# The last tile, the covariance and Newton's iteration moved into the stream's block, with the covariance blocks summed in PSUM

**Profiler page.** The page is one execution under the profiler, slowest core; times in us unless marked ns, Lnnn a source line. Parts: engine busy times, 40 slices in busy tenths (PEclk is TensorE's granted clock), DMA queues, the critical chain, the costliest instruction groups (busy, mean ns, idle before and its releaser), DMA issues. The chain is left out here.

```text
span 2617.1 us, 36721 instructions
## 1 busy us (share of the span) xinstructions
PE 2509.4 (96%) x11139; PEld 1887.7 (72%) x11139; DVE 1965.7 (75%) x2634; ACT 1708.7 (65%) x2963; POOL 1369.2 (52%) x1160
## 2 busy tenths in 40 slices
PE   5999999999999999999999999999999985999998
PEld 3677777777777777777777777777777763888887
DVE  7678787878787878787878787878787753566665
ACT  4676767676767676767676767677766740555555
POOL 3465666666666666666666666666665550111111
PEclk8999999999999999999999999999999995999999
DMA  2444444454545454545454545454544443899995
GB/s 88 122 130 130 130 127 134 123 138 118 143 115 144 112 144 115 145 113 145 115 140 118 142 117 143 115 143 117 142 119 107 120 121 129 291 356 354 356 356 212
DMA packets 192459, 407.48 MB, mean 156 GB/s; under 512 B 89376, under 2 KB 93856, under 8 KB 192288
## 3 DMA queue, kind: packets, MB, share of 16 engines
q1 hardware_dynamic: 155424, 271.20, 32.8%
q0 software_dynamic: 36864, 134.23, 20.1%
HBM read 201.66 MB, written 134.22 MB: 128 GB/s over the span
## 5 line engine op out<-in xcount | busy, mean ns | idle before, releaser
L643 ACT ACTIVATE e_val<-ps_st 128x512 f32<-128x512 f32 x1024 | 594.3, 596 | 368.1 <-PE ps_st L532 366.7
L635 ACT ACTIVATE dump<-ps_scores,neg_max 128x1024 bf16<-128x1024 f32 x512 | 570.1, 1113 | 249.9 <-DVE neg_max L756 247.3
L756 DVE TENSOR_REDUCE neg_max<-ps_scores 128x1 fp32r<-128x1024 f32 x512 | 624.5, 1220 | 107.6 <-PE ps_scores L495 105.4
L908 POOL TENSOR_TENSOR e_lo<-e_val,e_hi 128x512 fp32r<-128x512 f32 x256 | 330.1, 1290 | 394.8 <-ACT e_hi L652 239.9
L561 PE MATMUL ps_oy<-e_val,g_val 128*128 128x512 f32 x1024 | 524.2, 593 | 0.0
L532 PE MATMUL ps_st<-theta,phi 97*128 97x512 f32 x1024 | 470.6, 460 | 7.6 <-PEq L944 3.7
L495 PE MATMUL ps_scores<-phi,theta 96*128 96x512 f32 x1024 | 390.4, 463 | 17.8 <-DVE g_pool L724 11.6
L903 POOL CAST e_hi<-e_val 128x512 fp32r<-128x512 f32 x384 | 263.7, 687 | 255.5 <-ACT e_val L643 145.5
L890 POOL TENSOR_TENSOR x_lo<-x_raw,x_hi 128x1024 fp32r<-128x1024 f32 x126 | 314.1, 2493 | 85.2 <-ACT x_hi L610 85.2
L920 POOL TENSOR_TENSOR y_split<-y_val,y_split 128x1024 fp32r<-128x1024 f32 x127 | 310.8, 2447 | 90.1 <-DVE y_split L816 90.1
L495 PEld LDWEIGHTS ps_scores<-phi,theta 96*128 96x128 f32 x1024 | 190.5, 192 | 160.6 <-issue 122.7
(11 more groups left out here) (175 smaller groups left out, 4761.1 us busy)
## 6 DMA issues: line engine op xcount, KB each, us to landing
x_raw<-in_xT SPq DMA_DIRECT2D x128, 512.0 KB, 5.6
x_nat<-in_xN SPq DMA_DIRECT2D x128, 512.0 KB, 5.1
y_sum<-y_val POOLq DMA_DIRECT2D x128, 512.0 KB, 5.5
y_spill<-y_val SPq DMA_DIRECT2D x127, 512.0 KB, 3.4
theta<-y_spill SPq DMA_DIRECT2D x64, 512.0 KB, 6.4
y_split<-y_spill SPq DMA_DIRECT2D x64, 512.0 KB, 6.4
out<-y_val POOLq DMA_DIRECT2D x64, 512.0 KB, 6.1
out<-x_nat POOLq DMA_DIRECT2D x64, 512.0 KB, 6.0
```

The source lines that it names most:

```text
L635: act.activation(dump[:, k % 2, :], half_of("chunk", k), ACT.Exp, bias=neg_max[:, t % TURNS, j:j + 1].bitcast(F32), accum_out=total[:, t % ...
L643: act.activation(e_val[:, q % RING, :], ps_st[:, q % 2, :], ACT.Exp).then_inc(s_e, 1)
L756: dve.tensor_reduce(neg_max[:, t % TURNS, j:j + 1], half_of("chunk", k), AX.X, ALU.max, negate=True).then_inc(s_max, 1)
L908: pool.tensor_tensor(e_lo[:, splits(q) % SPLIT_RING, :], e_val[:, q % RING, :], e_hi[:, splits(q) % SPLIT_RING, :].bitcast(F32), ALU.subtr ...
```

**Starting point.**

| | before |
|---|---|
| measured time, median of 3 runs | 2620.99 us |
| the profiled execution: its own time / the span of its trace | 2618.81 us / 2617.1 us |
| TensorE matmul (PE) busy | 2509.4 us, 96% |
| VectorE (DVE) busy | 1965.7 us, 75% |
| ScalarE (ACT) busy | 1708.7 us, 65% |
| GpSimd (POOL) busy | 1369.2 us, 52% |
| last attention matmul of the stream begins | 2145.15 us |
| first matmul of the whitening begins | 2229.96 us |

**Task.**

```python
theta, phi, g = x @ w_theta, maxpool2x2(x @ w_phi), maxpool2x2(x @ w_g)   # per image, 16 images of 64x64x256
y = sigma * (softmax(theta @ phi.T) @ g) @ w_out + x
# whitening over all images
f  = y_flat - mean(y_flat)                    # 256 channels x n, n = 16*64*64
ff = (1 - EPS) * (f @ f.T / (n - 1)) + EPS * eye(256)
L  = cholesky(ff, lower=True)
out = gamma * (inv(L) @ f) + beta
```

**Change tried.** The block of the stream no longer ends with the last tile. Its output is rounded, projected, split and multiplied in halves, ScalarE taking the high parts. The last tile isn't added to `y_sum`; TensorE sums its columns directly. Two constant matrices (`eps_ident`, `minus_total`) let TensorE sum the four terms of each covariance block in one PSUM bank, after which one instruction of VectorE scales it. Newton's turn issues the product for `wT` first, with a semaphore of its own, and the check of convergence is taken apart and moved. Four block ends, the barrier after the stream and the one after `newton` are gone.

```diff
-                    project_out(tiles - 1, 0)
-                    project_out(tiles - 1, 1)
+                    last = tiles - 1
+                    acc, room = (ps_scores[:, (len(items) + k) % 2, :] for k in range(2))
+                    pe.transpose(ps_st[:, 1, 0:P], below[:, :], ident[:, :]).then_inc(p_below, 1)
+                    project_out(last, 0)
+                    project_out(last, 1)
...
+                    moments_of(pe, acc, (last - 1) % Y_RING, True)
+                    for half in range(2):
+                        pe.wait_ge(f_ylo, half + 1)
+                        done = moments_of(pe, acc, last % Y_RING, False, half)
+                    done.then_inc(f_mom, 1)
+                    pe.wait_ge(s_ysum, 16 * last)
+                    for j in range(NC):
+                        pe.matmul(ps_st[0:1, 0, 0:C], ones[:, 0:1], y_sum[:, j, :], start=(j == 0), stop=False)
+                    for j in range(NC):
+                        sums = pe.matmul(ps_st[0:1, 0, 0:C], ones[:, 0:1], y_val[:, last % 3, j, :], start=False,
+                                         stop=(j == NC - 1))
+                    sums.then_inc(f_sum, 1)
+                    summary_tensor(pe, acc, room)
...
-                    round_o(tiles - 1)
-                    split_o(tiles - 1)
-                    residual(tiles - 1, 0)
-                    residual(tiles - 1, 1)
-                    split_y(tiles - 1)
-                    split_y_lo(tiles - 1)
+                    for half in range(2):
+                        cols = slice(half * C, (half + 1) * C)
+                        dve.tensor_copy(o_hi[:, last % 2, cols], ps_oy[:, last % 2, cols]).then_inc(f_ohi, 1)
+                        dve.wait_ge(f_ohi, half + 1)
+                        dve.tensor_tensor(o_lo[:, last % 2, cols], ps_oy[:, last % 2, cols],
+                                          o_hi[:, last % 2, cols].bitcast(F32), ALU.subtract).then_inc(f_olo, 1)
+                    dve.tensor_scalar(eps_ident, ident[:, :], WHITEN_EPS, None, ALU.mult).then_inc(f_eps, 1)
+                    dve.tensor_scalar(minus_total, ident[:, :], -float(TOTAL), None, ALU.mult).then_inc(f_eps, 1)
+                    residual(last, 0)
+                    residual(last, 1)
...
-                    sum_y(tiles - 1)
-                    pool.wait_ge(s_ysum, 16 * tiles)
-
-            nc.all_engine_barrier(sems_to_clear=range(cleared[0].num, cleared[-1].num + 1))
+                    pool.wait_ge(s_ysum, 16 * (tiles - 1))
+
+            if opening:
+                nc.all_engine_barrier(sems_to_clear=range(cleared[0].num, cleared[-1].num + 1))
...
+        def summary_tensor(pe, acc, room):
...
+            for k, (row, hh, hl, lh) in enumerate(blocks):
...
+                pe.matmul(bank[k], minus_total, flat[:, hh:hh + P], start=True, stop=False)
+                pe.matmul(bank[k], minus_total, flat[:, hl:hl + P], start=False, stop=False)
+                pe.matmul(bank[k], flat[:, lh:lh + P], minus_total, start=False, stop=False)
+                if k == 0:
+                    pe.wait_ge(f_row, 1)
+                col = 0 if k == 0 else P
+                pe.matmul(bank[k], row_s[0:1, row:row + P], row_s[0:1, col:col + P], start=False, stop=True
+                          ).then_inc(p_a, 1)
...
+                    pe.wait_ge(f_wT, state)
+                    pe.matmul(ps_st[:, 0, 0:P], a, wT, start=True, stop=True).then_inc(p_product, 1)
+                    pe.wait_ge(f_product, turn)
+                    pe.matmul(ps_st[:, 1, 0:P], wT, product, start=True, stop=True).then_inc(p_error, 1)
+                    pe.wait_ge(f_step, turn)
+                    pe.wait_ge(f_w, state)
+                    pe.matmul(ps_oy[:, 1, 0:P], w, step_T, start=True, stop=True).then_inc(p_wT, 1)
+                    pe.matmul(ps_oy[:, 0, 0:P], step_T, w, start=True, stop=True).then_inc(p_w, 1)
...
-        covariance(nc, sem("s_cov"), y_sum, row_s, mean, hl, a_mat, moment, ident, ones,
-                   ps_scores, ps_st, ps_oy, TOTAL, y_slots, landed, yN)
-        newton(nc, sem("s_newton"), a_mat, schur, above, below, ident, ones, product, step_T, off,
-               dcol, settled, settled_rows, w_inv, w_invT, b_mat, x_mat, w_10, ps_scores, ps_st, ps_oy)
-
-
-        nc.all_engine_barrier()
...
```

More of the change, by code:

```diff
@@ L281, in split_before, with moments_of @@
             return earlier[-n] if len(earlier) >= n else None
-        def moments_of(pe, acc, slot, first):
-            for j in range(NC):
+        def moments_of(pe, acc, slot, first, half=None):
+            for j in range(NC) if half is None else (2 * half, 2 * half + 1):
                 y2 = y_split[:, slot, j, :]
@@ L349, in out_bank @@
             def out_bank(t, half):
-                return (t + half) % 2 if t == tiles - 1 else t % 2
+                return (t + 1 - half) % 2 if t == tiles - 1 else t % 2
             def which(k):
@@ L429, in _ @@
                                      y_val[:, last % 3, rows_of, :]).then_inc(s_yst[last % 3], 16)
+                    summary_sync(sp, last_q)
                     for k in range(3):
@@ L564, in project_out @@
                     def project_out(t, half):
-                        if half == 0:
+                        if t == tiles - 1:
+                            pe.wait_ge(f_olo, half + 1)
+                            pe.wait_ge(s_y, 2 * t)
+                        elif half == 0:
                             pe.wait_ge(s_olo, t + 1)
-                        elif t < tiles - 1:
+                        else:
                             pe.wait_ge(s_y, 2 * t + 1)
-                        else:
-                            pe.wait_ge(s_y, 2 * t)
                         for k in range(2):
@@ L601, in _ @@
                                 item_rest(at_step[q][0])
-                    project_out(tiles - 1, 0)
-                    project_out(tiles - 1, 1)
+                    last = tiles - 1
[3 more added lines that the diff above has]
+                    project_out(last, 1)
+                    half_free(len(items))
+                    half_free(len(items) + 1)
+                    pe.wait_ge(s_yhi, last)
+                    pe.wait_ge(s_ylo, last)
+                    moments_of(pe, acc, (last - 1) % Y_RING, True)
[11 more added lines that the diff above has]
+                    summary_tensor(pe, acc, room)
                 @block.scalar
@@ L700, in _ @@
                             split_x(k + 2)
+                    last = tiles - 1
+                    act.wait_ge(s_mom, last // 2)
+                    for half in range(2):
+                        act.wait_ge(s_y, 2 * last + half + 1)
+                        act.copy(y_split[:, last % Y_RING, 2 * half:2 * half + 2, 0:C],
+                                 y_val[:, last % 3, 2 * half:2 * half + 2, :]).then_inc(f_yhi, 1)
+                    summary_scalar(act)
                 @block.vector
@@ L878, in _ @@
                             split_g_lo(k)
-                    round_o(tiles - 1)
-                    split_o(tiles - 1)
-                    residual(tiles - 1, 0)
-                    residual(tiles - 1, 1)
-                    split_y(tiles - 1)
-                    split_y_lo(tiles - 1)
+                    last = tiles - 1
+                    dve.wait_ge(s_av, MB * tiles)
+                    dve.wait_ge(s_yps, 2 * (last - 1))
+                    for half in range(2):
+                        cols = slice(half * C, (half + 1) * C)
[7 more added lines that the diff above has]
+                    residual(last, 1)
+                    for half in range(2):
+                        rows_of = slice(2 * half, 2 * half + 2)
+                        dve.wait_ge(f_yhi, half + 1)
+                        dve.tensor_tensor(y_split[:, last % Y_RING, rows_of, C:], y_val[:, last % 3, rows_of, :],
+                                          y_split[:, last % Y_RING, rows_of, 0:C].bitcast(F32), ALU.subtract
+                                          ).then_inc(f_ylo, 1)
+                    moments_done = sum(kind == "moments" for _step, kind, _k in items)
+                    dve.wait_ge(s_momadd, moments_done)
+                    summary_vector(dve, *(ps_scores[:, (len(items) + k) % 2, :] for k in range(2)))
                 @block.gpsimd
@@ L985, in attention_whitening_kernel @@
         off = more[:, 5, :]
+        eps_ident = more[:, 2, :]
+        minus_total = more[:, 6, :]
         rinv = sb("rinv", [P, 1])
@@ L1006, in attention_whitening_kernel @@
         assert B * TILES % len(y_slots) == 0
-        covariance(nc, sem("s_cov"), y_sum, row_s, mean, hl, a_mat, moment, ident, ones,
-                   ps_scores, ps_st, ps_oy, TOTAL, y_slots, landed, yN)
-        newton(nc, sem("s_newton"), a_mat, schur, above, below, ident, ones, product, step_T, off,
-               dcol, settled, settled_rows, w_inv, w_invT, b_mat, x_mat, w_10, ps_scores, ps_st, ps_oy)
-        nc.all_engine_barrier()
+        f_ohi = sem("f_ohi")
```

(153 more changed lines are left out.)

113 lines of the change are left out of this document (removed).

**Forecast.** The prediction took the serial chain between the last attention matmul and the whitening as the bound: 10.5 + 9.5 - 1.5 + 6 + 1 = 25.5 us off 2620.99 gives 2595.5 us, range 2590.5 to 2600.5.

**Effect.** Change in run time: -1.0%.

| | before | after |
|---|---|---|
| measured time, median of 4 runs | 2621.52 us (2618.73 to 2623.20) | 2594.70 us (2593.69 to 2595.89) |
| the profiled execution: its own time / span | 2618.81 / 2617.1 us | 2595.89 / 2594.2 us |
| ratio after / before | | 0.9899, 95% interval 0.9882 to 0.9916 |
| rounding of the last output begins | 2145.58 us | 2147.33 us |
| first matmul of the whitening | 2229.96 us | 2205.13 us |

The change takes 26.8 us off the median. The profiled spans differ by only 22.9 us: the profiled execution of before was one of its fastest and that of after its slowest. In the traces the last rounding begins 1.75 us later after the change and the whitening takes 1.92 us longer, and the rest is 26.58 us shorter.

The account below looks back on a forecast made before the run.

Parts of the forecast that it names:

- What comes off the chain comes off the time one for one: Between last attention matmul and whitening: nothing overlaps, every step waits for the one before, so savings shorten the time equally.
- The last tile and the moments: Rounding of last output to addition of moments: 17.0 us before, about 6.5 us after; gain 10.5 us.
- The covariance: Addition of moments to first step of Newton's start: 15.0 us before, about 5.5 us after; gain 9.5 us.
- Less 1.5 us: Before Newton's first product: the other two blocks and the mean stand ahead in TensorE's queue, costing 1.5 us.
- Newton's iteration: Product for wT first saves 0.6 us a turn, about 4.5 us for eight; check off path 1.5; gain 6 us.
- One barrier less there may give 1 us: Between Newton and fold, 4.2 us before: one barrier less may give 1 us.
- The strongest way to the other side: Longer block disturbs steady loop: 0.25 us more in each of 128 tiles, about 2627 us; slower by over 0.2%: chance 0.02.

**Why the prediction was right.**

The main cause: the kernel has a serial chain between the last attention matmul and the whitening, and the change shortened it from 84.4 to 57.8 us in the traces, 26.6 us; the time fell by 26.8 us, from 2621.52 to 2594.70 us, against a forecast of 2595.5. The largest link is that the moments of the last two tiles no longer wait for the last tile's accumulating DMA: put back alone, with the early tile reads kept out of its way, it cost 6.9 us of time. The covariance blocks made by VectorE, put back alone, cost 4.8 us, the old order of Newton's turn 5.0 us, and barriers with block ends 2.2 us, which is at the edge of the noise.

- "What comes off the chain comes off the time one for one": it does, within the scatter of the runs. Four parts undone at once gave 20.1 us back; one by one they sum to 18.9 us. That nothing overlaps on the chain held for the old order only: in the new one the column sums run beside the addition of the moments.
- The last tile and the moments, forecast gain 10.5 us: from the rounding of the last output to the addition of the moments 16.95 us before and 6.43 after, 10.52 us. The forecast named the DMA, the barrier and the products as what made the 10.7 us of idle time, unsized. With only the DMA's wait put back, and the early tile reads kept out of its way, the stretch took 14.71 us, 8.3 us more; with only barriers and block boundaries put back, behind the column sums, the whole time rose by 2.2 us (2596.90 us). So 8.3 of the 10.5 us are the DMA's. Most of the rest is the barrier and the block start that stood between the DMA and the moments: in the trace of before TensorE began 2.1 us after the DMA had landed, without them 0.1 us after. That place wasn't tried in a run. Part of the DMA's price is TensorE's clock, which the forecast didn't mention: before, after 8.0 us of idle time, most of the moments' matmuls of 512 columns took 0.63 us at a granted clock of 0.50, and all of the moments 5.7 us; in the changed kernel they took 0.40 us at a granted clock of 1.00, and all of the moments 3.7 us.
- The covariance, forecast gain 9.5 us: 15.04 us before and 5.15 after, 9.9 us. The new stretch beat the forecast of 5.5 us because the two groups of column sums start 1.73 us apart and not 1.89. With the three blocks alone made as before, by seventeen instructions of VectorE in a row, the kernel took 2599.52 us and the stretch 11.25 us, so the blocks are 6.1 us of the 9.9. The rest was not tried alone; its old parts are 1.95 us of column-wise sums in TensorE, the transposed mask and the block starts. A column sum of 256 columns costs 0.43 us (1.73 us for four, by the starts of the two groups). The Trainium skill, "FP8 and Floating Point Precision", section "TensorE Precision Notes", says that true FP32 takes four passes through the array; the estimate from it and the 2.4 GHz level at one column a cycle, 4 x 256 / 2.4 GHz = 0.43 us, agrees with this trace.
- "Less 1.5 us", for the two blocks and the mean that stand in TensorE's queue before Newton's first product: this term was too large. It measured 0.47 us (2.45 us before, 2.92 after), because TensorE was still at full clock and did the rest of the queue in 2.9 us, most of it in the shadow of VectorE's start. With the blocks put back on VectorE, and so nothing in the queue, the stretch took 2.26 us: the queue itself costs 0.66 us.
- Newton's iteration, forecast gain 6 us: 40.26 us before, 33.97 after, 6.3 us. The turn fell from 4.16 to 3.53 us as forecast (0.6 us). With only the old order put back the kernel took 2599.67 us and the iteration 38.31 us: 4.3 us from the order. The other 1.9 us can be told apart in the traces. With all four parts undone the check stays off the path and all turns run at the lower clock, and the iteration took 39.13 us: 1.1 us for the check and what moved with it, where the forecast had 1.5. The remaining 0.8 us are the clock, which the forecast didn't have: with only the old order put back the first turn took 3.34 us, where it took 4.16 us before.
- "One barrier less there may give 1 us", between Newton and fold: it gave 0.26 us (4.35 to 4.09 us). What fills these 4 us was not tried. This term was wrong in size, as the 1.5 us for the queue was.
- Not forecast at all: the whitening took 1.92 us longer in the profile after (382.27 us for 380.35), since its clock rose later. It looks like chance and no cost of the change: of eight profiles, in four it took 380.4 us and in four 382.2 to 382.7, and each of the two groups holds kernels with most of the change in place. Each kernel was traced only once, so this isn't shown; that the four runs of the changed kernel fall into two pairs (2593.69 and 2593.87, 2595.53 and 2595.89 us) fits it.
- The strongest way to the other side was that the longer block disturbs the steady loop, by where its instructions lie or by early reads that press on the last transfers. The loop wasn't disturbed by more than the profiles scatter: from a rounding at 107 us to the last one 2039.0 us pass before and 2040.2 us after, and 2038.9 to 2041.0 us in the six kernels with a part undone. The early reads have a real mechanism, but the change had taken away what it would hurt. With the DMA of the last tile put back in the changed kernel it landed after 8.3 us instead of 4.5, and holding the reads back took 4.6 us off (2606.13 to 2601.58 us).

So the three large terms were right in mechanism and to 0.4 us in size, and the two small ones were off by 1.0 and 0.7 us in opposite directions, which is luck for the sum. Undoing four of the parts leaves 5.5 us of the gain (2614.82 for 2620.28 us). In the traces it leaves 8.0 us of the chain (76.37 for 84.38 us), 6.65 of them ahead of Newton's start and 1.1 in the iteration, while the last rounding began 2.4 us later than in the trace of before. What is left of the change there is that no barrier stands ahead of the moments (about 2 us), the halves of the last tile, the sums over columns, the mask made early and the check; these have not been tried one by one.

**What to carry to other kernels.**

At the join of two well-filled stages, list every start from the last result of the one to the first work of the other, and ask of each link whether it needs what it waits for: here a transfer that nobody needed for the moments made their stretch 8.3 us longer and the kernel 6.9 us slower, while barriers and block ends put back at other places cost about 2 us, and the old one in front of the moments about 2 us by the trace. A small transfer on such a chain should be done without or kept clear of large reads that are started early; and in a chain of small matmuls and small VectorE steps, give each product its own semaphore and put the one that the next step needs first.

**What the runs showed of the hardware that was not expected.**

The last tile's accumulating DMA, 512 KB, landed 4.5 us after its issue in the kernel before, 8.3 us after it beside early reads, with the DMA engines' share at 0.97, and again 4.5 us after it with the reads held. The Trainium skill, "DMA: Bandwidth & Descriptors", section "SWDGE vs HWDGE vs iDMA", says that a DMA which accumulates can be issued from GpSimd only. In this trace it is issued from GpSimd, with 0.87 us on that engine; so its work can't be moved to the queue of the plain reads, and keeping the two apart is a matter of order.

A Newton turn, four small FP32 matmuls and four small VectorE steps in a chain, took 3.53 us at a granted clock of 0.50 (1.2 GHz) and 2.61 us at 1.00 (2.4 GHz), in the same kernel (the DMA put back, the reads held). The clock stayed up for the first turn, after TensorE had been busy with the moments, sums and blocks just before, and fell in the second. In the kernel with the blocks on VectorE, where TensorE stood idle for 5.6 us before Newton's first product, the first turn already took 3.54 us. VectorE's copies of the first four turns, and the busy table of a turn at either level:

```profile
2169.72 0.29 DVE L1134 COPY x_raw<-ps_st 128x128 f32<-128x128 f32 x1 [1.16 <-PE ps_st L1081]
...
2172.33 0.29 DVE L1134 COPY x_raw<-ps_st 128x128 f32<-128x128 f32 x1 [0.36 <-PE ps_st L1081]
...
2175.85 0.29 DVE L1134 COPY x_raw<-ps_st 128x128 f32<-128x128 f32 x1 [0.46 <-PE ps_st L1081]
...
2179.38 0.29 DVE L1134 COPY x_raw<-ps_st 128x128 f32<-128x128 f32 x1 [0.46 <-PE ps_st L1081]
```

```profile
2169.70:2172.30 2.60, 1.69 (x8) 1.11 (x8) 1.29 (x5) 0.00 (x0) 0.00 (x0) 1.00 1.03 413
2175.80:2179.40 3.60, 2.78 (x9) 1.93 (x8) 1.18 (x5) 0.00 (x0) 0.00 (x0) 0.50 0.97 388
```

Some 0.9 us a turn hang on the clock; an estimate for eight turns is 7 us (8 x 0.92). Whether it can be had was not tried.

The start of the whitening depends on when the clock rises. The busy table of its first stretches, before and then after:

```profile
2230.00:2234.00 4.00, 3.54 (x16) 3.20 (x16) 1.02 (x1) 1.44 (x2) 0.00 (x0) 0.58 0.21 57
2234.00:2240.00 6.00, 5.74 (x32) 4.88 (x33) 3.63 (x5) 2.69 (x4) 0.57 (x1) 1.00 0.63 204
```

```profile
2205.00:2209.00 4.00, 3.65 (x16) 3.28 (x16) 0.85 (x1) 1.20 (x2) 0.00 (x0) 0.50 0.19 50
2209.00:2214.00 5.00, 4.57 (x14) 3.59 (x15) 1.92 (x3) 1.15 (x2) 0.00 (x0) 0.54 0.52 173
```

In the one the clock is up 4 us after the start, in the other 8 us after. And the start of the last rounding, with the same stream code before it, stood anywhere from 2145.58 to 2149.47 us in the eight profiles; so a link of a few microseconds is read from differences inside one trace, not from spans.
